# A shared expert cut as 384 and 320 inner columns, with two tail products stacked in one matmul

## The diff under test

The shared expert's inner columns are split as 384 (three whole blocks of 128) and 320 (two blocks and 64 rows) in place of twice 352 (two blocks and 96 rows). For the 320 slot the 64-row tail has its high activations twice, in partitions 0 to 63 and 64 to 127, and its down weights as high half in the lower and low half in the upper 64 partitions. High by high and high by low are then one matmul of 128 rows, and low by high is one of 64. The down product of the 320 slot has eight matmuls, that of the 384 slot nine. A second ScalarE copy of 64 columns makes the doubled activations, and a second load of the 64 rows and a second VectorE operation the stacked weights. The padding of the shared down weights' landing buffer is left out. Routed slots are unchanged.

```diff
+    WIDE = KH * P
+    NARROW = 2 * H - WIDE
+    TAIL = NARROW - (KH - 1) * P
...
+        sg, su = [w[:, E:EX, :, :, :].rearrange("p e k a h -> p (e k a h)").rearrange("p (k a n) -> p k a n", k=KD, a=2)
+                  for w in (wg, wu)]
+        sd = wd[:, E:EX, :, :, :].rearrange("p e k a d -> p (e k) a d")
+        cols = [slice(0, WIDE), slice(WIDE, 2 * H)]
...
-        act = sb("act", [P, H], F32)
-        a16 = sb("a16", [P, 2, H], F16)
+        act = sb("act", [P, WIDE], F32)
+        a16 = sb("a16", [P, 2, WIDE], F16)
...
+                s.width = (WIDE, NARROW)[s.half] if shared else H
...
-                    sp.dma_start(dst[0:HR, (KH - 1) * D:KH * D], src[whole:H, :]).then_inc(signal, 16)
+                    sp.dma_start(dst[0:n - whole, (KH - 1) * D:KH * D], src[whole:n, :]).then_inc(signal, 16)
+                    if n == NARROW:
+                        sp.dma_start(dst[TAIL:P, (KH - 1) * D:KH * D], src[whole:n, :]).then_inc(signal, 16)
...
-                if q % 3 == DOWN:
-                    a.wait_ge(s_pad, q // 3 + 1)
+                if q % 3 == DOWN and q >= 6:
+                    a.wait_ge(s_pad, q // 3 - 1)
...
-                    nc.scalar.activation(act[:, :], p_g[s.par], ACT.Silu, scale=col(cg, s.n)).then_inc(s_silu, 1)
+                    nc.scalar.activation(act[:, 0:s.width], p_g[s.par][:, 0:s.width], ACT.Silu, scale=col(cg, s.n)).then_inc(s_silu, 1)
...
-                    nc.scalar.activation(a16[:, HI, :], act[:, :], ACT.Copy, scale=fsm[:, 2:3]).then_inc(s_ahi, 1)
+                    if s.width == NARROW:
+                        nc.scalar.activation(a16[:, HI, NARROW:WIDE], act[:, WIDE - P:NARROW], ACT.Copy, scale=fsm[:, 2:3])
+                    nc.scalar.activation(a16[:, HI, 0:s.width], act[:, 0:s.width], ACT.Copy, scale=fsm[:, 2:3]).then_inc(s_ahi, 1)
...
+                if q == 5:
+                    last = KH - 1
+                    V.scalar_tensor_tensor(out=lo[:, 0:last], in0=src[:, 0:last], scalar=small[:, 8 + q % 2:9 + q % 2],
+                                           in1=hi[:, 0:last], op0=ALU.mult, op1=ALU.subtract)
+                    V.scalar_tensor_tensor(out=hi[TAIL:P, last], in0=src[TAIL:P, last],
+                                           scalar=small[TAIL:P, 8 + q % 2:9 + q % 2], in1=hi[TAIL:P, last],
+                                           op0=ALU.mult, op1=ALU.subtract).then_inc(s_wfree, 1)
...
-                    V.scalar_tensor_tensor(out=act[:, :], in0=p_u[s.par], scalar=col(cu, s.n), in1=act[:, :],
+                    w_ = slice(0, s.width)
+                    V.scalar_tensor_tensor(out=act[:, w_], in0=p_u[s.par][:, w_], scalar=col(cu, s.n), in1=act[:, w_],
                                            op0=ALU.mult, op1=ALU.mult).then_inc(s_a, 1)
...
                 if s.shared:
-                    return w[:, s.expert, k, half, :]
+                    return sd[:, s.half * KH + k, half, :] if w is wd else (sg if w is wg else su)[:, k, half, cols[s.half]]
...
-                            pe.matmul(dst[s.par], ht[:, s.hpar, HI, k, :], weights(w, s, e, k, wh),
+                            pe.matmul(dst[s.par][:, 0:s.width], ht[:, s.hpar, HI, k, :], weights(w, s, e, k, wh),
...
-                            m = P if k < KH - 1 else HR
-                            mm = pe.transpose(p_at[0:m, a_, k, :], a16[:, a_, k * P:k * P + m], ident16[:, :])
+                            m = min(P, prev.width - k * P)
+                            rows = a16[:, a_, k * P:k * P + m]
+                            if m == TAIL and a_ == HI:
+                                m, rows = P, a16[:, HI, k * P:(k + 1) * P]
+                            mm = pe.transpose(p_at[0:m, a_, k, :], rows, ident16[:, :])
...
                     parts = [(k, a_, b_) for k in range(KH) for a_, b_ in ((HI, HI), (HI, LO), (LO, HI))]
+                    if prev.width == NARROW:
+                        parts.remove((KH - 1, HI, LO))
                     for m, (k, a_, b_) in enumerate(parts):
-                        rows = P if k < KH - 1 else HR
+                        rows = min(P, prev.width - k * P)
+                        if rows == TAIL and a_ == HI:
+                            rows = P
```

More of the change, by code:

```diff
@@ L60, in adaln_moe_kernel @@
     SLOTS = (ET + 1) * P
+    assert 2 * TAIL == P and KD * WIDE == KH * D
     assert TPB == 2 and ET % 2 == 1 and S1T % 2 == 1 and (T - S1T) % 2 == 1 and N1 % 2 == 0
@@ L190, in adaln_moe_kernel @@
         p_fth, p_at = halves(0, KD), halves(1, KH)
-        p_g = [ps[:, 2, 0:H], ps[:, 3, 0:H]]
-        p_u = [ps[:, 4, 0:H], ps[:, 5, 0:H]]
+        p_g = [ps[:, 2, :], ps[:, 3, :]]
+        p_u = [ps[:, 4, :], ps[:, 5, :]]
         p_y = [ps[:, 6, :], ps[:, 7, :]]
@@ L347, in landed @@
             kind = q % 3
-            return s_wld[kind], (q // 3 + 1) * (32 if kind == DOWN else 16)
+            return s_wld[kind], (q // 3 + 1) * (32 if kind == DOWN else 16) + 16 * (kind == DOWN and q >= 5)
         def w_views(q, half):
             kind, e = chunk(q)
+            if e >= E and kind != DOWN:
+                n = (WIDE, NARROW)[e - E]
+                return (sg, su)[kind][:, :, half, cols[e - E]], landing(q)[:, 0:KD * n].rearrange("p (k n) -> p k n", n=n)
             k, n = (KH, D) if kind == DOWN else (KD, H)
@@ L375, in load_w @@
                     half = e - E
-                    src = [ws_gate[:, half * H:(half + 1) * H], ws_up[:, half * H:(half + 1) * H],
-                           ws_down[half * H:(half + 1) * H, :]][kind]
+                    src = [ws_gate[:, cols[half]], ws_up[:, cols[half]], ws_down[cols[half], :]][kind]
+                    n = (WIDE, NARROW)[half]
                 else:
-                    src = [we_gate, we_up, we_down][kind][e]
+                    src, n = [we_gate, we_up, we_down][kind][e], H
                 dst, signal = landing(q), s_wld[kind]
@@ L384, in load_w @@
                                  src[0:whole, :].rearrange("(k p) d -> p k d", p=P)).then_inc(signal, 16)
-                    sp.dma_start(dst[0:HR, (KH - 1) * D:KH * D], src[whole:H, :]).then_inc(signal, 16)
+                    sp.dma_start(dst[0:n - whole, (KH - 1) * D:KH * D], src[whole:n, :]).then_inc(signal, 16)
+                    if n == NARROW:
+                        sp.dma_start(dst[TAIL:P, (KH - 1) * D:KH * D], src[whole:n, :]).then_inc(signal, 16)
                 else:
-                    sp.dma_start(dst[:, 0:KD * H].rearrange("p (k h) -> p k h", h=H),
+                    sp.dma_start(dst[:, 0:KD * n].rearrange("p (k h) -> p k h", h=n),
                                  src.rearrange("(k p) h -> p k h", p=P)).then_inc(signal, 16)
@@ L809, in scale_w @@
                 scale_from(small[:, 8 + q % 2:9 + q % 2], ex).then_inc(s_wsc, 1)
-            pad_behind = {max(q - 2 if q < Q1 else same_place(q) - 1, 0): q for q in range(DOWN, QN, 3)}
+            pad_behind = {max(q - 2 if q < Q1 else same_place(q) - 1, 0): q for q in range(DOWN + 6, QN, 3)}
             def low_w(q):
@@ L817, in low_w @@
                 v.wait_ge(s_whi, q + 1)
-                V.scalar_tensor_tensor(out=lo, in0=src, scalar=small[:, 8 + q % 2:9 + q % 2], in1=hi,
-                                       op0=ALU.mult, op1=ALU.subtract).then_inc(s_wfree, 1)
+                if q == 5:
[5 more added lines that the diff above has]
+                                           op0=ALU.mult, op1=ALU.subtract).then_inc(s_wfree, 1)
+                else:
+                    V.scalar_tensor_tensor(out=lo, in0=src, scalar=small[:, 8 + q % 2:9 + q % 2], in1=hi,
+                                           op0=ALU.mult, op1=ALU.subtract).then_inc(s_wfree, 1)
                 if q in pad_behind:
@@ L1084, in slot @@
                     v.wait_ge(s_silu, n)
-                    V.scalar_tensor_tensor(out=act[:, :], in0=p_u[s.par], scalar=col(cu, s.n), in1=act[:, :],
+                    w_ = slice(0, s.width)
+                    V.scalar_tensor_tensor(out=act[:, w_], in0=p_u[s.par][:, w_], scalar=col(cu, s.n), in1=act[:, w_],
                                            op0=ALU.mult, op1=ALU.mult).then_inc(s_a, 1)
                     v.wait_ge(s_a, n)
-                    row_max(fsm[:, 0:1], act[:, :]).then_inc(s_amx, 1)
+                    row_max(fsm[:, 0:1], act[:, w_]).then_inc(s_amx, 1)
                     v.wait_ge(s_amx, n)
@@ L1096, in slot @@
                     v.wait_ge(s_ahi, n)
-                    V.scalar_tensor_tensor(out=a16[:, LO, :], in0=act[:, :], scalar=fsm[:, 2:3], in1=a16[:, HI, :],
+                    V.scalar_tensor_tensor(out=a16[:, LO, w_], in0=act[:, w_], scalar=fsm[:, 2:3], in1=a16[:, HI, w_],
                                            op0=ALU.mult, op1=ALU.subtract).then_inc(s_alo, 1)
@@ L1270, in gate_up_low @@
                     for w, dst in ((wg, p_g), (wu, p_u)):
-                        mm = pe.matmul(dst[s.par], ht[:, s.hpar, LO, k, :], weights(w, s, e, k, HI),
```

(1 more changed line is left out.)

## What the kernel has to compute

```python
# x: 16 x 256 x 512 (4096 tokens, D = 512); E = 8 experts, two for each token
h = x @ W.T + (x @ A[idx].T) @ Bm[idx].T * scalings[idx]      # per sample
shared = (silu(h @ Ws_gate) * (h @ Ws_up)) @ Ws_down          # inner size 704
scores = softmax(h @ W_router); topk_vals, topk_idx = top_k(scores, 2)
h_e = silu(h @ We_gate[e]) * (h @ We_up[e])                   # inner size 352, each expert e
routed = sum over the two chosen e of topk_val_e * (h_e @ We_down[e])
out = x + routed + shared
```

## The kernel as it stood

| what | value |
|---|---|
| median of three runs (lowest, highest) | 1044.46 us (1041.68, 1048.4) |
| profiled execution, its own time; its span | 1045.22 us; 1043.5 us |
| busy: PE, PEld, DVE, ACT, POOL | 1010.4, 624.7, 550.4, 545.0, 313.5 us |
| mean granted TensorE clock, share of full speed | 0.995 |
| silu L727, product L1085, row maximum L749 (128x352 each) | 553, 584, 520 ns |
| high half L731, low half L1097 (128x352 each) | 588, 585 ns |
| copy of turned activations L720 (128x768) | 810 ns |
| down result added to the sum, DVE L1112 (128x512) | 746 ns |

### Profiler output for the unedited kernel

The page is one execution under the profiler, slowest core; times in us unless marked ns, Lnnn a source line. Parts: engine busy times, 40 slices in busy tenths (PEclk is TensorE's granted clock), DMA queues, the critical chain, the costliest instruction groups (busy, mean ns, idle before and its releaser), DMA issues.

```text
span 1043.5 us, 22611 instructions
## 1 busy us (share of the span) xinstructions
PE 1010.4 (97%) x7483; PEld 624.7 (60%) x7484; DVE 550.4 (53%) x1447; ACT 545.0 (52%) x747; POOL 313.5 (30%) x422
## 2 busy tenths in 40 slices
PE   4999999899999999999999999999999999989997
PEld 3666666556556666666666666666666666645654
DVE  6888887377766665663333333333333333444453
ACT  3788876534555544445555555555555555422332
POOL 1011002001777300024444444444444544330000
PEclk9999999999999999999999999999999999999999
DMA  5567767523334532124444444444444444382111
GB/s 172 170 232 235 228 234 248 192 72 133 89 120 128 133 119 89 52 72 81 83 87 81 80 83 83 85 80 81 81 88 74 88 83 78 63 281 80 61 60 40
DMA packets 66953, 120.56 MB, mean 116 GB/s; under 512 B 13592, under 2 KB 23976, under 8 KB 66376
## 3 DMA queue, kind: packets, MB, share of 16 engines
q0 software_dynamic: 19216, 46.31, 22.5%
q1 hardware_dynamic: 47688, 73.57, 21.6%
HBM read 75.80 MB, written 52.71 MB: 123 GB/s over the span
## 4 chain that ended last, share of the span: by engine, by line
PE 74%; DVE 13%; DMA 8%; ACT 2%; SPq 1%; issue 1%; ACTq 0%; DVEq 0%
PE ps L1264 28%; PE ps L1316 23%; PE ps L1271 14%; DMA wu<-in_x_dram 5%; PE ps L1296 4%; PE ps L1152 3%; DVE wg L788 1%; PE ps L1145 1%; DVE small L749 1%; DVE h L794 1%; DVE wg L818 1%; DVE wu L818 1%; DMA ht_dram<-hturn 1%; DMA out_dram<-acc 1%; DVE wg L786 1%
## 5 line engine op out<-in xcount | busy, mean ns | idle before, releaser
L1264 PE MATMUL ps<-wg,ht 128*128 (+1 forms) x1080 | 325.3, 313 | 4.0 <-DMA ht<-ht_dram 3.9
L1264 PE MATMUL ps<-wu,ht 128*128 (+1 forms) x1080 | 325.0, 313 | 0.0
L1316 PE MATMUL ps<-wd,at 128*128 (+3 forms) x1215 | 286.5, 381 | 3.2 <-ACT at L720 3.2
L1085 DVE SCALAR_TENSOR_TENSOR act<-ps,cu,act 128x352 f32<-128x352 f32 x135 | 78.8, 584 | 361.8 <-ACT act L727 361.6
L731 ACT ACTIVATE a<-act,fsm 128x352 f16<-128x352 f32 x135 | 79.4, 588 | 236.1 <-DVE fsm L765 236.1
L1316 PEld LDWEIGHTS ps<-wd,at 128*128 128x128 f16 (+1 forms) x1215 | 117.7, 98 | 132.3 <-issue 9.6
L720 ACT ACTIVATE at<-ps 128x768 f16<-128x768 f16 x135 | 109.3, 810 | 131.3 <-PE ps L1296 131.3
L1271 PE MATMUL ps<-wg,ht 128*128 (+1 forms) x540 | 163.0, 312 | 0.0
L1271 PE MATMUL ps<-wu,ht 128*128 (+1 forms) x540 | 163.0, 313 | 0.0
L1264 PEld LDWEIGHTS ps<-wg,ht 128*128 128x128 f16 x1080 | 105.6, 98 | 61.3 <-DMA ht<-ht_dram 4.4
L1264 PEld LDWEIGHTS ps<-wu,ht 128*128 128x128 f16 x1080 | 105.9, 98 | 56.0
(11 more groups left out here) (193 smaller groups left out, 1073.0 us busy)
## 6 DMA issues: line engine op xcount, KB each, us to landing
wu<-in_x_dram SPq DMA_DIRECT2D x32, 256.0 KB, 4.5
h_dram<-h SPq DMA_DIRECT2D x32, 256.0 KB, 2.1
ht_dram<-hturn SPq DMA_DIRECT2D x32, 256.0 KB, 2.4
ht<-ht_dram SPq DMA_DIRECT2D x32, 256.0 KB, 3.1
acc<-in_x_dram SPq DMA_DIRECT2D x21, 256.0 KB, 2.7
sum_dram<-acc SPq DMA_DIRECT2D x21, 256.0 KB, 2.0
out_dram<-sum_dram POOLq DMA_DIRECT2D x21, 256.0 KB, 8.0
sum_dram<-in_x_dram POOLq DMA_DIRECT2D x12, 256.0 KB, 6.9
```

Of the source, the lines that this page charges most:

```text
L1085: V.scalar_tensor_tensor(out=act[:, :], in0=p_u[s.par], scalar=col(cu, s.n), in1=act[:, :], op0=ALU.mult, op1=ALU.mult).then_inc(s_a, 1)
L1264: pe.matmul(dst[s.par], ht[:, s.hpar, HI, k, :], weights(w, s, e, k, wh), start=(k == 0 and wh == HI), stop=False)
L1316: mm = pe.matmul(p_y[prev.par], at[0:rows, prev.par, a_, k, :], weights(wd, prev, e, k, b_)[0:rows], start=(m == 0), stop=(m == len(parts) ...
```

## Expected

The prediction took TensorE to bound the kernel where the change acts, in the late shared slots. It summed 1044.5 - 6.9 + 2.2 + 1.0 to about 1041 us, range 1036.5 to 1045.5 with 8 chances in 10.

## Timing with the edit

Change in run time: +0.6%.

| | before | after |
|---|---|---|
| median (lowest to highest), seven runs each | 1046.11 us (1041.68 to 1048.4) | 1052.81 us (1049.15 to 1055.03) |
| ratio, 95% interval | 1 | 1.006 (1.0044 to 1.0075) |
| profiled execution: time; span | 1045.22; 1043.5 us | 1049.15; 1047.4 us |
| busy: PE, PEld, DVE, ACT | 1010.4, 624.7, 550.4, 545.0 us | 1013.4, 617.1, 549.6, 552.9 us |
| TensorE matmuls | 7483 | 7451 |

What follows compares the result with a forecast made beforehand.

Steps and rivals of the forecast that it cites:

- TensorE bounds the shared slots: Late shared slots: the chain of waits steps from one TensorE group to the next, 5.87 us a slot.
- one 512-column matmul less saves 0.217 us a tile: Shared down product: one of eighteen 512-column matmuls goes, saving 0.217 us a tile, 6.9 us over 32 tiles.
- the price of the slots after the split: Shared slots: gate and up cost the same together, about 0.163 us for 384 columns and 0.136 for 320.
- The 0.07 us a tile that the copy of the turned activations was to cost: 320 slot: transposes and low products fill 1.43 us before the down weights load, no longer 1.53; 2.2 us lost in all.
- The longer chain of the 384 slot: 384 slot: wide activations take 0.16 us more while their cover shrinks by 0.217 and 0.217; estimate 1 us lost.
- The slower case that the prediction named: Wide chain overruns 0.3 us a tile as VectorE and ScalarE also prepare expert weights: 1050 us; slower by over 1%, 0.03.

## Afterwards

### Why the prediction was wrong

The prediction was 1041 us (1036.5 to 1045.5), slightly faster; the measured time was 1052.8 us against 1046.1.

**Main cause.** The change makes two of TensorE's instructions in each 320-column slot 64 wide: the transpose of the low tail (64 columns) and the last down matmul (64 rows). TensorE stops for 0.10 to 0.11 us each time it goes between a full-width instruction and one of these, four times for each tile of tokens: the transposes took 0.45 in place of 0.34 us, the eight gate and up matmuls behind them 1.41 for 1.30, the eight down matmuls 1.83 for 1.73, and the sixteen behind those 2.28 for 2.17. That is 0.43 us a tile, at most 13.8 us over 32 tiles, against 0.217 us a tile (6.9 us) saved by the matmul that went. With both instructions at full width, and the rest of the change kept, the kernel took 1044.9 us, 0.998 of the kernel before. With the transpose alone at full width it took 1047.5, with the down matmul alone 1050.1 us, and each cleared its own two stops and left the other two. With the 64-row matmul done twice in a row it took 1060.1 us, and its nine down matmuls took 2.04 us where eight had taken 1.83, one plain matmul more (0.21 us): the cost is of the change of width and not of the 64 rows.

The Trainium skill's page "TensorEngine Tiling (Array Packing)" lists tiles of 128, 64 and 32 rows and columns under "Available Configurations" and says under "Key Properties" that "Changing tiling mode (not just tile) drains the TensorE". The trace agrees, if a 64-row or 64-column instruction counts as a mode of its own: it shows a stop of 0.10 to 0.11 us a change, though not what the engine does in it. The 96-row matmuls and 96-column transposes of the kernel before show no such stop (nine down matmuls in 1.95 us, a third of them 96 rows).

**Point by point.**

- That TensorE bounds the shared slots held for most tiles: in undisturbed ones the profile's chain of waits runs through TensorE alone, and the only other waits found there are two short ones of the second shared stage, told below.
- That one 512-column matmul less saves 0.217 us a tile held as a term: with the stops taken away, undisturbed tiles of the first shared stage took 11.50 us against 11.72.
- The step that failed is the price of the slots after the split. The eight down matmuls of the 320 slot were put at 0.217 us each, the transposes at 0.34 us as before and the gate and up matmuls in proportion to their columns, as though a 64-wide tail streamed like the 96-wide one. The matmuls themselves do; what was left out is the stop on either side. It turned -0.22 into +0.21 us a tile in the first shared stage (11.72 to 11.93). In the second, where the copy below adds 0.05, it came to +0.27 (11.72 to 11.99). Over the 21 tiles of the first and the eight of the second that follow a wait for a transfer this is 21 x 0.21 + 8 x 0.27 = 6.6 us, against 6.7 measured (4.6 to 7.8 by the interval). That the two agree so closely is partly luck: in the two profiles the stages differ by 7.9 us, with late weights and the early tiles below in it.
- The 0.07 us a tile that the copy of the turned activations was to cost came in the second shared stage alone, at 0.05 us, so at most 0.6 us in place of 2.2. Nine down matmuls and the wait before them took 2.00 us there in place of 1.95. In the first the down product follows at once (1.09 and then 1.94 us). The difference is a register instruction of the second stage's loop: it holds the wait for the copy, and the weights load 0.12 us after the copy's end, against 0.05 us in the first shared stage.
- The longer chain of the 384 slot was put at 1 us in all. In undisturbed tiles of the change it cost nothing, as the stops give it back the time it lacks. With the stops gone it costs 0.12 us a tile in the second shared stage, at most 1.3 us over 11 tiles, and nothing in undisturbed tiles of the first.
- The slower case that the prediction named, an overrun of that chain by 0.3 us a tile (1050 us), came near the time mostly for a reason that was not at work: the copy and the long chain were still there when the stops were taken away and the slowdown went. It was at work in two early tiles of the first shared stage, in which VectorE also works out the routing and the chain of waits runs through ScalarE and VectorE. They took 12.3 and 12.0 us in the kernel before, 12.9 and 12.6 in the change, and 12.7 and 12.4 still without the stops.
- Not foreseen: routed experts' weights that land late hold tiles up. In the one profile of the kernel without the stops, four tiles took 12.6 to 14.1 us in place of 11.5 to 11.6, 6.5 us in all; in the kernel before and in the change it was 0.7 and 1.0 us. With these weights queued earlier the kernel without the stops took 1041.8 us, and the kernel before took 1044.7, so the split without stops is worth about 3 us, not the 7 of the saved matmuls. The two early tiles take 0.4 us more than before, and the second shared stage gains hardly anything (11.69 against 11.72 us a tile). How much late landings cost in a run that wasn't profiled stays open, and so what they did to the 6.7 us.

### What to carry to other kernels

Before a tail is cut to 64 rows or columns to save a matmul, count the changes of tile width that it puts into the stream: each cost about half of a 512-column matmul here, so a tail that puts one 64-wide instruction between full ones (two changes) gives the saving away. Keep such a tail at full width where the spare rows can hold zeros or something negligible, or put 64-wide instructions of one kind side by side, as two 64-row matmuls were here. And when TensorE gains time in a slot that was full, look at which chain was covered by the time that went.

### What the runs showed of the hardware that was not expected

- A 64-row or 64-column instruction among full-width ones cost 0.10 to 0.11 us on entry and again on exit, and the loader stood idle 0.43 us before a load of 64-row weights; 96-row and 96-column tiles cost nothing of the kind.
- Two 64-row matmuls in a row paid for one entry and one exit (2.04 against 1.83 us).
- In the looped stage a register instruction held the wait for ScalarE's copy, and the weights loaded 0.12 us after the copy's end in place of 0.05. The profile's views name no engine for the loader's idle time there ("issue", 0.22 us), although the copy's end was what it waited for.
